# A two-layer recurrence on one core: the first layer's product columns written with a step

### Which function is being tuned?

```python
def _L0_gnn_ref(x, W1, b1, W2, b2):
    B, T, D = (8, 1024, 512)
    def step(memory, token):
        h = jnp.concatenate([token, memory], axis=-1)          # (8, 1024)
        h = jax.nn.gelu(h @ W1.T + b1, approximate=False)      # first layer, 1024 wide
        proposed = h @ W2.T + b2                               # second layer, 512 wide
        g = jax.nn.sigmoid(proposed)
        memory = memory * (1.0 - g) + proposed * g
        return (memory, memory)
    x_t = jnp.swapaxes(x, 0, 1)
    init = jnp.zeros((x.shape[0], x.shape[2]), dtype=x.dtype)
    _, mems = jax.lax.scan(step, init, x_t)
    return jnp.swapaxes(mems, 0, 1)
```

### What does the change do?

The four slots of a first-layer output tile change places with its batch rows: before, a tile's 32 columns were ordered slot by slot (8 batch rows in each); after, they are ordered batch row by batch row, with the 4 slots of a row side by side. TensorE writes the same 24 columns in the same order of time, but each run of 8 batch rows with a step of 4 words. VectorE's reduction over slots reads neighbouring words where it read with a step of 8 words. ScalarE's write of slot 3 gets a step of 4 words. The second layer's banks keep their order.

```diff
-        y_ps = [b[:, 0:GT * SLOTS * B].rearrange("p (m s b) -> p m s b", s=SLOTS, b=B) for b in y_bank]
-        y_slots = psum[:, 2:6, 0:GT * SLOTS * B].rearrange("p g (m s b) -> p g m s b", s=SLOTS, b=B)[:, :, :, PARTS, :]
+        y_ps = [b[:, 0:GT * SLOTS * B].rearrange("p (m b s) -> p m b s", s=SLOTS, b=B) for b in y_bank]
+        y_slots = psum[:, 2:6, 0:GT * SLOTS * B].rearrange("p g (m b s) -> p g m b s", s=SLOTS, b=B)[:, :, :, :, PARTS]
...
                         nc.vector.tensor_reduce(pre_sum[:, GT * g:GT * g + GT, :],
-                                                y_ps[g].rearrange("p m s b -> p m b s"),
+                                                y_ps[g],
                                                 AX.X, ALU.add).then_inc(ysum_ready[g], 1)
...
                 def product(banks, m, per, w, parts, k, first):
 
                     at = (m % per) * SLOTS * B
+                    columns = banks[m // per][:, at:at + W]
+                    if parts is mem_hi:
+                        columns = y_ps[m // per][:, m % per, :, 0:PARTS].rearrange("p b s -> p s b")
                     for i in range(2):
-                        last = nc.tensor.matmul(banks[m // per][:, at:at + W], w[i][:, k, m * P:(m + 1) * P],
+                        last = nc.tensor.matmul(columns, w[i][:, k, m * P:(m + 1) * P],
                                                 parts[:, k, :, :], start=first and m % per == 0 and i == 0,
                                                 stop=True, skip_group_check=True)
                     return last
```

### Where does the old version spend its time?

How to read it: one execution, slowest core, us unless ns; L and a number is a source line. 1 busy time by engine, 2 the same in 40 slices (tenths; PEclk the granted TensorE clock), 3 DMA queues, 4 the chain that set the end, 5 groups by cost and what they waited for, 6 DMA issues and landing times. The chain is left out here.

```text
span 7205.8 us, 360256 instructions
## 1 busy us (share of the span) xinstructions
PE 6598.7 (92%) x146376; PEld 5171.8 (72%) x146376; DVE 4962.6 (69%) x26368; ACT 2805.3 (39%) x11165; POOL 230.2 (3%) x1035
## 2 busy tenths in 40 slices
PE   6999999999999999999999999999969999999999
PEld 4888888888888888888888888888854444444444
DVE  6777777777777777777777777777765555655556
ACT  1444444444444444444444444444422222122221
POOL 0000000000000000000000000000000000000000
PEclk6555555555555555555555555555559999999999
DMA  1000000000000000000000000000010000100001
GB/s 60 4 21 4 21 4 21 21 4 21 4 21 4 21 4 21 21 4 21 4 21 4 21 4 21 21 4 21 4 69 25 29 30 24 35 25 30 30 24 33
DMA packets 64504, 140.33 MB, mean 19 GB/s; under 512 B 7360, under 2 KB 7360, under 8 KB 63168
## 3 DMA queue, kind: packets, MB, share of 16 engines
q1 hardware_dynamic: 63168, 119.57, 5.3%
HBM read 85.99 MB, written 33.55 MB: 17 GB/s over the span
## 5 line engine op out<-in xcount | busy, mean ns | idle before, releaser
L560 PEld LDWEIGHTS psum<-mem,w1m_hi 128*128 128x128 f16 x32768 | 1865.9, 104 | 510.5 <-ACT mem L357 446.6
L560 PE MATMUL psum<-mem,w1m_hi 128*128 128x24 bf16 x32768 | 1974.2, 181 | 260.6 <-DVE mem L397 209.1
L560 PEld LDWEIGHTS psum<-hid,w2t_hi 128*128 128x128 f16 x32768 | 1905.6, 104 | 380.5 <-DVE hid L500 362.8
L560 PE MATMUL psum<-hid,w2t_hi 128*128 128x24 bf16 x32768 | 2042.2, 183 | 92.7 <-DVE hid L500 17.3
L560 PE MATMUL psum<-hid,w2t_lo 128*128 128x24 bf16 x32768 | 2023.9, 181 | 11.8 <-issue 11.5
L560 PE MATMUL psum<-mem,w1m_lo 128*128 128x24 bf16 x32768 | 1976.8, 181 | 4.3
L560 PEld LDWEIGHTS psum<-hid,w2t_lo 128*128 128x128 f16 x32768 | 1932.0, 105 | 0.0
L560 PEld LDWEIGHTS psum<-mem,w1m_lo 128*128 128x128 f16 x32768 | 1853.7, 104 | 10.4 <-issue 10.4
L337 ACT ACTIVATE hid<-pre_sum 128x16 f32<-128x16 f32 x4096 | 865.8, 216 | 1116.8 <-DVE pre_sum L493 1108.7
L493 DVE TENSOR_REDUCE pre_sum<-psum 128x16 f32<-128x64 f32 x4096 | 875.0, 223 | 409.8 <-PE psum L560 397.9
L500 DVE TENSOR_TENSOR hid<-hid 128x16 f32<-128x16 f32 x8192 | 998.4, 170 | 136.9
(11 more groups left out here) (199 smaller groups left out, 7221.7 us busy)
## 6 DMA issues: line engine op xcount, KB each, us to landing
xa<-in_x SPq DMA_DIRECT2D x72, 256.0 KB, 4.7
rows_l<-x SPq DMA_DIRECT2D x9, 2048.0 KB, 8.8
xc<-in_x SPq DMA_DIRECT2D x64, 256.0 KB, 4.2
x<-xo SPq DMA_DIRECT2D x64, 256.0 KB, 3.3
xr<-x SPq DMA_DIRECT2D x64, 256.0 KB, 2.7
out<-o SPq DMA_DIRECT2D x64, 256.0 KB, 2.0
adj_sb<-in_adj SPq DMA_DIRECT2D x1, 4096.0 KB, 13.2
adj_m<-in_adj SPq DMA_DIRECT2D x1, 4096.0 KB, 21.3
```

The costliest lines, as they stand in the source:

```text
L560: last = nc.tensor.matmul(banks[m // per][:, at:at + W], w[i][:, k, m * P:(m + 1) * P], parts[:, k, :, :], start=first and m % per == 0 an ...
```

### How fast was the old version?

| what | before |
|---|---|
| median of 3 runs | 7201.55 us |
| profiled execution, its own time | 7207.56 us |
| span of that execution | 7205.8 us |
| mean granted TensorE clock over the span | 0.632 |
| PE busy | 6598.7 us (92%) |
| PEld (weight loads) busy | 5171.8 us (72%) |
| DVE busy | 4962.6 us (69%) |
| ACT busy | 2805.3 us (39%) |
| POOL busy | 230.2 us (3%) |

### Did it help?

The kernel now needs 2.5% more time.

The kernel after takes 7384.67 us (median of 4 runs, 7382.36 to 7387.53) against 7204.33 us before: a ratio of 1.025, 95% interval 1.0232 to 1.0268, or 180 us more. The profiled execution has a span of 7381.2 us. The mean granted TensorE clock rose at the same time, from 0.632 to 0.895: the kernel is slower with a faster clock.

The account below looks back on a forecast made before the run. The prediction took each token's serial chain, with TensorE's matmul spacing and VectorE's work between layers, as the bound. Reduction savings of at most 5 us and hidden TensorE and ScalarE writes summed to 0 to -5 us: 7200 us, range 7170 to 7280.

Parts of the forecast that it names:

- The reads: VectorE's reduction over slots: neighbouring words save 0 to 5 ns, only on the last of four reductions, at most 5 us.
- ScalarE's stepped slot write: ScalarE's 0.23 us write of slot 3: hidden behind the second layer's 1.7 us of matmuls, even if doubled.
- TensorE's write: First-layer matmul output to PSUM: a stepped write keeping a column's pace costs nothing; up to a third slower also hides.
- The likeliest case: Whole kernel: the three accesses together change 0 to -5 us, giving 7200 us; chance of same time 0.61.
- the 7 ns that the prediction saw to spare: First-layer matmul spacing of 26.5 ns: 24 columns stream in about 19 ns, the rest belongs to the weight load.
- The other side: First-layer stepped writes take two turns a column, 38 ns for 24, adding 754 us, near 7955 us; chance of slower 0.26.

### Why was the prediction wrong?

The main cause: TensorE needs two turns (cycles of its clock) for each column that it writes without a neighbour, and that made the kernel 180 us slower. At 1.2 GHz, where this kernel's recurrence ran before, that puts first-layer matmuls 40 ns apart where side-by-side columns left them 26.5 ns apart. A kernel without any step that wrote 48 neighbouring columns for each 24 took 7381.06 us, against 7384.67 us for the changed kernel and about 7200 us for the one before, with the same 40 ns and the same mean clock (0.894 and 0.895): the step's whole effect is that of doubled columns.

**The reads: right.** The prediction held that VectorE's reduction already read its stepped words in about 1 ns each, so that neighbouring words would save next to nothing. It takes 223 ns before and after. With the readers' new order alone, and TensorE writing side by side, the kernel took 7201.48 us, a ratio of 1.000 (0.999 to 1.001) to before.

**ScalarE's stepped slot write: right.** It lies behind the second layer's products; the same run shows no cost of it.

**TensorE's write: the step that failed.** The likeliest case had a stepped column keep its pace, or lose at most a third and hide behind the weight load, for a sum of 0 to -5 us and a time of 7200 us. The trace of before had no stepped write by TensorE, so the pace was assumed. The runs put two turns in its place: 40 ns for 24 columns at 1.2 GHz (24 x 2 x 0.83 ns), with a step of 2 words as with 4 (7382.48 us), and 26.8 ns for 16 columns, which all but hides, at 7183.5 us. So the price is the column's and not the matmul's, and the 7 ns that the prediction saw to spare in each 26.5 ns were too little for a doubling. The Trainium skill's page "TensorE: Matmul & The Clock Gate", section "Step-by-step: what each phase is for", says that results leave the array one column per cycle and are written to PSUM. For neighbouring columns the runs agree (48 in 40.0 ns at 1.2 GHz); for stepped ones the measurement decides, and it says two.

**The other side: the mechanism was named, its size missed.** The prediction gave two turns for each column as the strongest way to a slower kernel, with 11.5 ns for each of 64 matmuls in all 1024 tokens: 754 us, to end near 7955 us. Of a token whose whole first layer ran at 1.2 GHz this was nearly right: 2504 ns against 1773 ns, 731 ns more. In part that was luck: with stepped columns the starts lay 40 ns apart, 13.5 ns more and not 11.5, but a wait between the layer's two halves was gone (at that border two starts were 116 ns apart at the median before, and 40 in such a token). What the sum missed is that it took the clock of before as given. With the array at work longer, the granted clock over the recurrence rose from 0.51 to 0.88. At 2.4 GHz 48 turns are 20 ns and hide in a distance of 25 ns, so 629 of 1008 tokens paid nothing and took 4850 ns at the median instead of 4913, while 379 ran some or all of their first layer at 1.2 GHz. On average the first layer lost 192 ns a token and the second won 79; 61 ns more went into the stretches between the layers and between tokens. 174 ns x 1024 = 178 us of the measured 180. The Trainium skill's page "TensorE: Matmul & The Clock Gate", section "Wait — 56ns, not 53.3ns?", puts the least distance between matmul starts at about 25 ns however few the columns; the traces agree, with 25 ns for both layers at 2.4 GHz.

**Why the faster clock did not win the time back.** A wholly fast token is just 63 ns shorter than one of before, though the clock is twice as fast: starts only close up from 26.5 to 25 ns, and TensorE then waits longer for VectorE, 375.9 us for the memory's last part (201.5 before) and 158.4 us for the hidden row (17.3 before) in 5000 us of the recurrence.

Why the clock rose was not settled beyond this: the kernel with 48 neighbouring columns shows that longer work of the array is enough, without a step. TensorE's busy time in the profile fell (4642.81 to 4372.75 us of 5000) while the clock rose.

### What carries over to other kernels?

Keep the innermost run of a matmul's output in neighbouring words, and give the step to the reader: here VectorE's reduction read with a step of 8 words for nothing, while a step on TensorE's side doubled a column's time, from one turn to two. Whether that shows depends on what else paces the matmuls: work out turns at the clock that is granted, and compare them with the distance of the starts. And when a change alters how long TensorE's array works, look at the granted clock of the new run before holding any cost to the old one.

### What did the hardware show that was not expected?

- A stepped column of TensorE's output costs two turns: 40 ns for 24 columns at 1.2 GHz, for steps of 2 and of 4 words alike, as long as 48 neighbouring columns. The second layer's columns, which stayed side by side, start 25 ns apart at 2.4 GHz, as the stepped ones do: there the doubling cannot be seen.
- More work in the array brought more clock: with 24 neighbouring columns for each first-layer matmul the mean over the kernel was 0.632, with 16 stepped ones 0.770, with 24 stepped or 48 neighbouring ones 0.895 and 0.894. Half the clock before was therefore not a fixed condition of this kernel.
- Sixteen stepped columns, whose 32 turns just fit at 1.2 GHz, gave a kernel 0.25% faster than before, though 24 neighbouring columns need only 24 turns; the clock was higher in part of the tokens (0.70 over the recurrence), and the second layer, with its columns side by side, took 1824 ns a token instead of 1856.
